# The last batch's cross output in two parts, and TensorE's unread products behind semaphores

## The diff under test

For the last batch alone, the cross output is done in two parts. Heads 0 to 11 (`PART`) get their reciprocals, difference, squares, sums and denominator check in VectorE's slots 52 to 57 of the last attention turn, their Ln and Exp on ScalarE in slot 61, and their norm at the start of the last turn; the first of the two feature blocks (heads 0 to 7) is transposed in slot 2 of that turn. Heads 12 to 15 (`REST`) go the same way behind the last evacuation, with the check behind the squares. The 36 and 14 unread products become 14 in groups that each wait for one step's semaphore (`busy_to_norm`), and 12 of the same kind (`busy_to_x2`); the unread products at the program's start go from 18 to 16. In the same end, the statistics of the second norm go block by block behind each half of the residual sum, the copies of x2T go from VectorE to ScalarE, and the output is formed as y times keep first, then plus GELU times sel, with each block's statistics behind it. `wait_rest` waits for one count more than `wait`: the last batch's events of this chain occur twice.

```diff
-                    STATS3_AT=44, NORM3_AT=46)
+                    STATS3_AT=44, NORM3_AT=46, PART_AT=52)
+PLANS[B] = Plan(ATT2_FIRST=2)
+PART, REST = (0, 12), (12, H)
...
+    if n == at.ATT2_FIRST:
+        uses += [("T", ("attT2", 0), [("attT2_sb", 0)])]
     if n == at.ATT2_AT:
-        uses += [("T", ("attT2", c), [("attT2_sb", c)]) for c in range(DC)]
+        uses += [("T", ("attT2", c), [("attT2_sb", c)]) for c in range(1 if at.ATT2_FIRST >= 0 else 0, DC)]
...
+            def rest_rms(b):
+                ms = ms2[:, :, REST[0]:H]
+                wait_rest(act, b, "o2_ms")
+                nc.scalar.activation(ms, ms, ACT.Ln, bias=RMS_EPS, scale=1.0 / DH).then_inc(sem["rms_ln"], 1)
+                wait_rest(act, b, "rms_ln")
+                nc.scalar.activation(ms, ms, ACT.Exp, scale=-0.5).then_inc(sem["rms_r"], 1)
+
+            def part_rms(b):
+
+                ms = ms2[:, :, 0:PART[1]]
+                rsqrt(b, ms, ms, 1.0 / DH, RMS_EPS, ("o2_ms", 0), "rms_ln", "rms_r")
...
-                        rms(T)
+                        (rest_rms if T.n == B - 1 else rms)(T)
+                    if X is not None and X.n == B - 1 and n == at.PART_AT + 9:
+                        part_rms(X)
+                    if T is not None and n == at.ATT2_FIRST:
+                        to_sbuf(T, "attT2", "attT2_sb", att_T, [0])
                     if T is not None and n == at.ATT2_AT:
-                        to_sbuf(T, "attT2", "attT2_sb", att_T)
+                        to_sbuf(T, "attT2", "attT2_sb", att_T, [1] if T.n == B - 1 else range(DC))
...
+                    if T is not None and T.n == B - 1 and n == at.X2T_AT:
+                        to_sbuf(T, "x2T", "x2T_sb", att_T)
...
+            def reciprocals_of(b, heads):
+                lo, hi = heads
+                wait(dve, b, "o2_sb", hi // 2 - 1)
+                v.reciprocal(rden2[:, :, lo:hi].rearrange("p a h j -> p a (h j)"), o2[:, :, 2 * lo:2 * hi, DH]
+                             ).then_inc(sem["rden2"], 1)
...
+                r = rden2[:, :, lo:hi]
+                v.tensor_tensor(r, r, lam_w[:, lo:hi].unsqueeze(1).broadcast_to((P, TB, hi - lo, 2)), ALU.mult
+                                ).then_inc(sem["rden2_lam"], 1)
...
+            def check_cross(b, heads):
+                lo, hi = heads
...
+                dens, scratch = o2[:, :, 2 * lo:2 * hi, DH], ok_t.rearrange("p (a h) -> p a h", a=TB)[:, :, 2 * lo:2 * hi]
+                if heads is not REST:
+                    check_den(b, 2, dens, scratch)
+                    return
...
+            def difference_of(b, heads):
+                lo, hi = heads
...
+                num = o2[:, :, 2 * lo:2 * hi, 0:DH]
+                v.tensor_tensor(num, num, rden2[:, :, lo:hi].rearrange("p a h j -> p a (h j)").unsqueeze(3)
+                                .broadcast_to((P, TB, 2 * (hi - lo), DH)), ALU.mult).then_inc(sem["o2_norm"], 1)
...
+                both = o2[:].rearrange("p a (h j) c -> p a h j c", j=2)[:, :, lo:hi]
+                v.tensor_tensor(by_head(att2[:], lo, hi), both[:, :, :, 0, 0:DH], both[:, :, :, 1, 0:DH], ALU.add
+                                ).then_inc(sem["o2_diff"], 1)
...
+            def part_squares(b):
+
+                wait(dve, b, "o2_diff")
+                a4 = by_head(att2[:], *PART)
+                v.tensor_tensor(by_head(squares_sb, *PART), a4, a4, ALU.mult).then_inc(sem["o2_sq"], 1)
+                wait(dve, b, "o2_sq")
+                v.tensor_reduce(ms2[:, :, 0:PART[1]], by_head(squares_sb, *PART), AX.X, ALU.add).then_inc(sem["o2_ms"], 1)
+
+            def part_norm(b):
+                a4 = by_head(att2[:], *PART)
+                wait(dve, b, "rms_r")
+                v.tensor_tensor(a4, a4, ms2[:, :, 0:PART[1]].unsqueeze(3).broadcast_to((P, TB, PART[1], DH)), ALU.mult
+                                ).then_inc(sem["att2"], 1)
+
+            def rest_squares(b):
+                wait_rest(dve, b, "o2_diff")
+                a4 = by_head(att2[:], *REST)
+                v.tensor_tensor(by_head(squares_sb, *REST), a4, a4, ALU.mult).then_inc(sem["o2_sq"], 1)
+                wait_rest(dve, b, "o2_sq")
+                v.tensor_reduce(ms2[:, :, REST[0]:H], by_head(squares_sb, *REST), AX.X, ALU.add).then_inc(sem["o2_ms"], 1)
...
+                last = not b.exact and b.n == B - 1
+                lo = REST[0] if last else 0
+                a4 = by_head(att2[:], lo, H)
...
+                v.tensor_tensor(a4, a4, ms2[:, :, lo:H].unsqueeze(3).broadcast_to((P, TB, H - lo, DH)), ALU.mult
                                 ).then_inc(sem["att2"], 1)
...
+            def last_kept(b):
+
+                wait(dve, b, "keep")
+                for a in range(TB):
+                    v.tensor_scalar(y[:, a, :], y[:, a, :], keep[:, a:a + 1], None, ALU.mult).then_inc(sem["h_gs"], 1)
+
+            def last_output(b):
+                g4 = g_t.rearrange("p c (e d) -> p (c e) d", d=D)
+                for a in range(TB):
+                    wait(dve, b, "h_g", a // 2)
+                    wait(dve, b, "h_gs", a)
+                    v.scalar_tensor_tensor(y[:, a, :], g4[:, a, :], sel[:, a:a + 1], y[:, a, :], ALU.mult, ALU.add
+                                           ).then_inc(sem["y3"], 1)
+                    if a:
+                        layer_norm_block(b, y, ("y3", a - 1), 3, a - 1)
+                layer_norm_block(b, y, ("y3", TB - 1), 3, TB - 1)
+                layer_norm_aggr(b, 3)
...
+                    if T is not None and T.n == B - 1 and n == 0:
+                        part_norm(T)
                     if T is not None and n == at.LAST_BACK - 1:
...
-                    if T is not None and n == at.X2T_AT:
+                    if T is not None and T.n < B - 1 and n == at.X2T_AT:
                         to_sbuf(T, "x2T", "x2T_sb", att_T)
...
                     if T is not None and n in at.WO2_AT:
                         second_residual(T, at.WO2_AT.index(n))
+                        if T.n == B - 1:
+                            for a in (2 * at.WO2_AT.index(n), 2 * at.WO2_AT.index(n) + 1):
+                                layer_norm_block(T, y, ("y2", a // 2), 2, a)
...
-                    if T is not None and n == at.LAST_BACK:
+                    if T is not None and T.n == B - 1 and n == at.LAST_BACK:
+                        reciprocals_of(T, REST)
+                        difference_of(T, REST)
+                        rest_squares(T)
+                        check_cross(T, REST)
+                    if T is not None and T.n < B - 1 and n == at.LAST_BACK:
                         cross_reciprocals(T)
-                    if T is not None and n == at.LAST_BACK + 1:
+                    if T is not None and T.n < B - 1 and n == at.LAST_BACK + 1:
                         differential(T)
-                    if T is not None and T.n == B - 1 and n == at.MEAN_AT:
-                        last_squares(T)
-                    if T is not None and n == at.MEAN_AT:
+                    if T is not None and T.n < B - 1 and n == at.MEAN_AT:
                         mean_squares(T)
                     if T is not None and n == at.RMS_AT:
                         rms_norm(T)
-                    if T is not None and n == at.STATS2_AT:
+                    if T is not None and T.n < B - 1 and n == at.STATS2_AT:
                         layer_norm_stats(T, y, [("y2", a // 2) for a in range(TB)], 2)
+                    if T is not None and T.n == B - 1 and n == at.STATS2_AT:
+                        layer_norm_aggr(T, 2)
+                    if X is not None and X.n == B - 1 and n == at.PART_AT:
+                        reciprocals_of(X, PART)
+                    if X is not None and X.n == B - 1 and n == at.PART_AT + 1:
+                        difference_of(X, PART)
+                    if X is not None and X.n == B - 1 and n == at.PART_AT + 3:
+                        part_squares(X)
+                    if X is not None and X.n == B - 1 and n == at.PART_AT + 5:
+                        check_cross(X, PART)
...
-                    if T is not None and n in at.OUT_AT:
+                    if T is not None and T.n == B - 1 and n == at.SELECT_AT:
+                        last_kept(T)
+                        last_output(T)
+                    if T is not None and T.n < B - 1 and n in at.OUT_AT:
                         output(T, at.OUT_AT[n])
-                    if T is not None and n == at.STATS3_AT:
+                    if T is not None and T.n < B - 1 and n == at.STATS3_AT:
                         layer_norm_stats(T, y, [("y3", a) for a in range(TB)], 3)
...
+            def busy_to_norm(b):
+
+                wait(pe, b, "o2_sb", QUADS2 - 1)
+                keep_busy(2)
+                for event, times in (("rden2_lam", 3), ("o2_norm", 2), ("o2_diff", 2), ("o2_sq", 2), ("o2_ms", 1),
+                                     ("rms_ln", 1), ("rms_r", 1)):
+                    wait_rest(pe, b, event)
+                    keep_busy(times)
+
```

(116 more changed lines are left out.)

## The computation

```python
s1 = einsum('bhqd,bhkd->bhqk', q1, k1) * SCALE + attn_mask
s2 = einsum('bhqd,bhkd->bhqk', q2, k2) * SCALE + attn_mask
attn = softmax(s1) - lam * softmax(s2)
out = einsum('bhqk,bhkd->bhqd', attn, v)
out = out / sqrt(mean(out * out, axis=-1, keepdims=True) + EPS) * rms_scale
out = (out * (1.0 - LAMBDA_INIT)).transpose(0, 2, 1, 3).reshape(b, s, H * DH)
x2 = layernorm(x1 + out @ W_o)
scores = einsum('bld,d->bl', x2, w_router)
_, top_idx = top_k(scores, 384)                  # of 512 tokens in each batch
processed = gelu(selected @ w_block)             # the tokens of top_idx
y = layernorm(x2 + x2.at[batch_idx, top_idx].set(processed))
```

## Baseline

| | |
|---|---|
| time, median of 3 runs | 1416.01 us (1413.59 to 1417.83) |
| profiled execution | 1419.0 us, span 1417.4 us |
| busy over the span | TensorE 1200.8 us, VectorE 907.5, ScalarE 901.5, GpSimd 401.3 |
| exponentials of the last batch, last slots | 1365.52 to 1369.29 us, 4 of them |
| last product with values; its evacuation | ends 1370.39; 1370.46 to 1371.15 us |
| 36 unread products; 14 unread products | 1371.70 to 1379.63; 1390.41 to 1393.59 us |
| granted clock 1372 to 1382, 1382 to 1388, 1390 to 1398 us | 1.00, 0.50, 1.00 |
| four statistics of the second norm | 1.39 us, from 1391.22 |
| two copies of x2T on VectorE | 1.28 us, from 1396.66 |
| ranking and selection on VectorE | 1398.93 to 1403.85 us |
| last instruction ends | 1412.27 us |

### Profiler output for the unedited kernel

How to read it: one execution, slowest core, us unless ns; L and a number is a source line. 1 busy time by engine, 2 the same in 40 slices (tenths; PEclk the granted TensorE clock), 3 DMA queues, 4 the chain that set the end, 5 groups by cost and what they waited for, 6 DMA issues and landing times.

```text
span 1417.4 us, 21600 instructions
## 1 busy us (share of the span) xinstructions
PE 1200.8 (85%) x7680; PEld 504.8 (36%) x7680; DVE 907.5 (64%) x2388; ACT 901.5 (64%) x1023; POOL 401.3 (28%) x478
## 2 busy tenths in 40 slices
PE   9784889888998888889898888988888898989785
PEld 4433333324343343424333243433434243323223
DVE  5737454677567675757667675677756676647655
ACT  5453675685667757676666857568566766666661
POOL 6144113421253212612145212532026221300020
PEclk9896899999999999999999999999999999999896
DMA  6103475665747655485636757476554756689710
GB/s 185 35 1 89 116 174 149 146 184 137 168 127 160 183 134 141 120 209 126 171 105 148 196 129 183 133 161 165 149 141 130 185 135 164 185 206 238 268 46 17
DMA packets 104895, 206.86 MB, mean 146 GB/s; under 512 B 10384, under 2 KB 66320, under 8 KB 104784
## 3 DMA queue, kind: packets, MB, share of 16 engines
q1 hardware_dynamic: 103696, 201.51, 55.0%
q0 software_dynamic: 1088, 3.93, 0.7%
HBM read 184.43 MB, written 20.97 MB: 145 GB/s over the span
## 4 chain that ended last, share of the span: by engine, by line
PE 54%; DVE 22%; ACT 10%; issue 7%; DMA 5%; SPq 1%; POOL 0%; DVEq 0%; ACTq 0%
PE psM L1582 18%; PE psO L1740 11%; PE psM L1593 7%; PE psM L1653 6%; PE psS L1719 6%; ACT ex L845 4%; PE psO L1701 4%; ACT ex L837 3%; PE psS L1686 3%; DVE mask_t L1022 2%; DMA mask_t<-mask_dram 2%; DMA scratch<-stag 2%; DVE stag L1126 2%; ACT L801 1%; DVE work L1072 1%
## 5 line engine op out<-in xcount | busy, mean ns | idle before, releaser
L845 ACT ACTIVATE ex<-psS 128x1024 f32<-128x1024 f32 x512 | 507.9, 1025 | 284.5 <-PE psS L1719 283.0
L1740 PE MATMUL psO<-ex,vals 128*17 128x512 f32 x2048 | 280.9, 621 | 22.0 <-issue 8.6
L707 POOL TENSOR_SCALAR_AFFINE_SELECT ex<-ex 128x256 f32<-128x256 f32 (+1 forms) x224 | 111.6, 513 | 546.7 <-ACT ex L837 546.1
L1719 PE MATMUL psS<-q_st,k_st 64*128 64x512 f16 x1024 | 197.6, 397 | 39.1 <-ACT ex L845 37.2
L1022 DVE SCALAR_TENSOR_TENSOR mask_t<-mask_t 128x512 f32<-128x512 f32 x236 | 167.1, 710 | 58.8 <-DMA mask_t<-mask_dram 58.5
L837 ACT ACTIVATE ex<-psS 128x1024 f32<-128x1024 f32 x160 | 162.4, 1022 | 4.6 <-PE psS L1686 4.5
L1719 PEld LDWEIGHTS psS<-q_st,k_st 64*128 64x128 f16 x1024 | 46.2, 93 | 295.7 <-ACT ex L845 151.3
L1593 PE MATMUL psM<-ident,stag 128*128 128x128 f16 x1024 | 80.3, 231 | 59.6 <-DVE stag L1130 25.2
L1145 DVE CAST stag<-psM 128x512 f16<-128x512 f32 x64 | 44.1, 690 | 126.3 <-PE psM L1653 126.3
L1686 PE MATMUL psS<-q_st,k_st 128*128 128x384 f16 (+3 forms) x512 | 97.7, 305 | 25.5 <-ACT ex L837 17.5
L918 ACT ACTIVATE k_st<-psM 128x1024 f16<-128x1024 f16 x64 | 66.0, 1031 | 68.4 <-PE psM L1593 67.5
(11 more groups left out here) (150 smaller groups left out, 1767.5 us busy)
## 6 DMA issues: line engine op xcount, KB each, us to landing
mask_t<-mask_dram SPq DMA_DIRECT2D x236, 512.0 KB, 4.8
scratch<-stag SPq DMA_DIRECT2D x64, 256.0 KB, 3.3
k_st<-scratch SPq DMA_DIRECT2D x128, 128.0 KB, 6.2
q_st<-scratch SPq DMA_DIRECT2D x128, 128.0 KB, 4.0
q_st<-mask_dram SPq DMA_DIRECT2D x10, 512.0 KB, 7.5
k_st<-mask_dram SPq DMA_DIRECT2D x10, 512.0 KB, 5.5
xT<-xT_dram SPq DMA_DIRECT2D x8, 512.0 KB, 7.3
ctxT<-ctxT_dram SPq DMA_DIRECT2D x8, 512.0 KB, 5.1
```

The costliest lines, as they stand in the source:

```text
L707: nc.gpsimd.affine_select(out=view, in_=view, compare_op=ALU.is_ge, fill=0.0, base=0, pattern=[[0, view.shape[1]], [1, P]], channel_multip ...
L845: nc.scalar.activation(ex2(g), pair(b, 2, g)[:, :], ACT.Exp, scale=DH ** -0.5).then_inc(sem["exps2"], 1)
L1719: i = mm(pair(b, 2, n)[:, j * BANK:(j + 1) * BANK], k_st[rows, h, kb * P:(kb + 1) * P], q_st[rows, h, :], start=True, stop=True)
L1740: ins = mm(psO[cross_side(b, q)][32 * stream:32 * stream + VW, :], vals2[:, kb, 2 * q + hh, :], ex2(2 * i + hh)[:, j * BANK:(j + 1) * BANK ...
```

## Measured

Change in run time: -0.69%.

| | before | changed |
|---|---|---|
| median | 1415.27 us (1411.25 to 1420.54, 20 runs) | 1405.85 us (1399.06 to 1414.59, 20 runs) |
| ratio | | 0.9931, 95% interval 0.9916 to 0.9946 |
| profiled execution | 1419.0 us, span 1417.4 us | 1405.12 us, span 1403.5 us |
| instructions | 21600 | 21563 |

A forecast was written before the change was run, and what follows sets the result against it. During the last cross attention, ScalarE's exponentials and the products following them set the pace; then one dependent chain over VectorE, ScalarE and TensorE. Savings of 11.6 us less the price net 9.0: 1407.0 us, range 1402.5 to 1411.0.

The forecast's parts named there:

- the chain behind the last evacuation: From the reciprocals to the first transposes: four heads of sixteen take 3.7 us instead of 9.94, 6.2 saved.
- The early block: Transposes and copies up to the output projection: about 1.35 us instead of 2.65 with one block done earlier, 1.3 saved.
- The clock: Output projection: products behind each semaphore leave no long pause, so the clock holds; 3.7 us instead of 5.64, 1.9 saved.
- The price: At the last-but-one evacuation: it ends 3.1 us later, TensorE's transposes start about 2.0 late, Ln and Exp add 0.5.
- one of three things that together would end in 1418 us: Evacuation delayed by 6 us, clock falling in the pause, later products outlasting their chain: 1418 us; slower given 0.02.
- The smaller moves: Last batch's end: half the statistics hidden 0.65, two copies to ScalarE about 0.75, keep multiplication before GELU about 0.8 saved.
- The start: Program's start: two unread products fewer change nothing that can be counted.

## Afterwards

### Why the prediction was right, and where it was off

The prediction was 1407.0 us, 9.0 saved (its terms, 11.6 less 2.5, make 9.1); measured were 1405.85 us and a ratio of 0.9931 (0.9916 to 0.9946), 9.8 us.

**Main cause: the chain behind the last evacuation got shorter.** Doing twelve of the sixteen heads ahead took 6.6 us off the end of the batch (last product with values to last instruction) and added 2.3 ahead of it. Forecast was that the four heads left take 3.7 us from the reciprocals to the transposes in place of 9.94, because everything there waits for the step before it. Measured: 3.69. With everything changed but this split (and the start left at 18 products), these steps took 9.95 us again, the end of the batch 37.80 us and not 31.17, and the time was only 2.7 us under that of before (0.4 to 5.0).

**Why 3.69 and not a quarter of 9.94.** The check left the chain, which helps, but each short operation keeps a fixed part: the product with the reciprocals went from 2.28 us for 2048 columns to 0.69 for 512, the squares from 1.22 for 1024 to 0.42 for 256. From each pair follows a fixed 0.15 us or so. The Trainium skill, "VectorE: DVE Perf Modes", section "The TRN2 errata — SBUF-src ops pay a fixed extra latency per instruction", says that operations with operands in SBUF pay a fixed extra time per instruction, so that many small ones pay more; these rows agree.

**The early block: right number, wrong reason in part.** Transposing one feature block ahead was put at 1.3 us, and from the transposes to the projection 1.35 us pass in place of 2.65, as forecast. But of these 1.30 most is the clock: with the unread products alone put behind the semaphores in the kernel before, and both blocks still at the end, the same step took 1.83. The block itself is worth 0.48 us at a granted clock of 1.00, and 0.85 at 0.50 (1.80 in the change without the products). It cost nothing, since TensorE did it while VectorE evacuated the last group.

**The clock: right in this trace, not in every run.** The prediction took it as given that the projection of the kernel before runs at half the granted clock, and counted 1.9 us for products that follow each semaphore. In the profiled executions it is so: 5.64 us from the projection's start to its second residual sum against 3.82 (the projection's own rows are 5.60 and 3.72). The products did more than that: alone in the kernel before, they took 0.82 us off the step ahead of the projection, 1.88 off the projection and 0.49 off the ranking with the wait for the GELU behind it, 3.2 in all, and the time was 2.5 us shorter (0.3 to 5.0). With them taken out of the change the projection was slow again (5.81 us, behind 4.20 us without work) and the end 2.9 us longer. So the sum came out because the clock's part of the other steps had been booked under the early block and the output's new order.

But another execution with the same end, the kernel before with 16 products at the start, held 1.00 through the same 2.67 us stop, and its end took 39.98 us, not 42.93. The projection took 3.72 us in all five profiled executions with products behind the semaphores, and in one of the three without. So their worth is about 3 us in runs where the clock would have fallen and little where it would not (39.74 us against 39.98); the term was stated without this condition. In how many runs of the kernel before it fell is open. Over whole executions the mean granted clock was 0.961 in 29 runs of the kernel before and 0.963 in 12 with the products alone, which fits a fall in part of the runs but does not say where in the kernel it came. The Trainium skill, "TensorE: Matmul & The Clock Gate", section "What's actually happening", says that the clock is low by default and released by activity, and that the same kernel can differ from run to run in how many products run slow at its start; the two traces of one and the same end show such a difference at the end of a kernel.

**The price: right cause, right size.** Forecast was that the twelve heads' work delays the last evacuation but one on VectorE, that TensorE starts its transposes about 2.0 us late, and that Ln and Exp add 0.5. Measured: TensorE stood idle for 1.81 us there and started them 1.87 us later (counted from the copy of the last group but two into `o2`), and the stretch up to the last product with values grew by 2.28 against 2.5 forecast. With the squares and the check moved behind that evacuation, the wait was gone, and the stretch grew by 0.57 only. That the pause can pull the clock down was named only as one of three things that together would end in 1418 us: in two of three executions with it the eight products with values behind it took 1.83 and 1.91 us in place of 1.05. That cost 0.3 to 0.4 us.

**The smaller moves.** Statistics block by block, the copies on ScalarE and the output without the wait for the GELU were put at 0.65, 0.75 and 0.8 us; they took off 0.52, 0.77 and 1.10. Of the last, 0.60 lie ahead of the output's first instruction (the wait for the GELU was 0.64) and 0.50 behind it, where single multiplications, sums and statistics now alternate in place of dependent pairs. The 0.60 are not the new order's alone: with the products behind the semaphores and the old order, the faster feed-forward products (3.69 us in place of 5.38) already gave 0.49 of them. Where the clock holds, the new order thus gives 0.61, and the three moves together took 1.94 us off the end (39.74 to 37.80).

**The start.** Two products fewer were said to change nothing to be counted. Alone they gave a ratio of 1.0001 (0.9978 to 1.0025); up to 3 us cannot be excluded by that.

The steps between the two profiles sum to 9.5 us (11.76 less 2.28), inside the interval of the ratio. In part this agreement is luck: set against the execution of the kernel before whose clock held, the same sum is 6.5 us, which is below the interval. Where the rest of the measured 9.8 us comes from in such runs is not shown.

### What to carry to other kernels

Where the last of several equal pieces of work ends in a chain of dependent steps, do all that its earlier data allow while the bottleneck still runs, and leave only the last share behind it; count a fixed part for each operation, not only its share of the columns. Work that fills gaps on an engine that is not the bottleneck still delays what stands behind it in program order there: put it behind, not ahead of, the operation that the bottleneck waits for (here worth 1.7 us of the 2.3 that the split cost). A gain that rests on TensorE's clock in one trace should be checked in a second execution before it is counted in full, and its part should be told apart from that of an edit at the same step (here 0.82 of the 1.30 us at the early block).

### What the runs showed of the hardware

The same instructions with the same stop of 2.67 to 2.68 us saw the granted clock fall to 0.50 in one execution and stay at 1.00 in another. A shorter stop of 1.81 to 1.82 us, ahead of the transposes, was followed by 0.50 in two executions and by 1.00 in a third. With unread products behind each step's semaphore, the sixteen products of the output projection took 3.72 us in five executions of five, and the sixteen feed-forward products behind them 3.69 us; without them, the three executions took 5.60, 5.81 and 3.72 us at the first and 5.38, 6.13 and 5.07 us at the second.
